# The down projection by four contraction chunks with seven block products, and all of up and gate by seven

## What was changed

- Up and gate: 29 units instead of 27, none of the eight plain steps at the end.
- Down: the contraction of 8192 is cut into four chunks of 2048. In each of the first three, the 16 tiles are done in four units of two pairs, with seven block products (8 matmuls each, two matrices per unit: 112 matmuls), and the partial results are added by VectorE into 32 fp32 tiles in SBUF (`acc`). The fourth chunk is plain, 16 matmuls for each of the 32 steps, and `residual` adds `acc` to it.
- Mixing: chunk 0 is mixed ahead of and inside the first down unit; chunk c+1 is mixed during units 1 to 3 of chunk c. Chunk 0 is loaded from DRAM in units 15 and 26 of up, with the last 16 steps scattered from SBUF; chunks 1 to 3 are loaded from DRAM, 4 MB each, into two alternating buffers.
- Down weights have two groups of four slots, then twenty slots in the last chunk.

```diff
-UNITS = 27
-HEAD, TAIL = 12, 120
+UNITS = 29
+HEAD = 12
+DOWN_UNITS = 12
+FAR = 112
...
+    for du in range(DOWN_UNITS):
+        c, m, e = du // 4, 4 * (du % 4), 14 * (UNITS + du)
+        unit_at.append(len(later))
+        later += [(dwd[m, c], pe_prod, e + 13), (dwd[m + 1, c], pe_prod, e + 11),
+                  (dwd[m + 2, c], pe_prod, e + 14), (dwd[m + 3, c], pe_prod, e + 12)]
+        slot_of += [4 * (du % 2) + k for k in range(4)]
...
+        def down_unit(du):
...
+            for a in range(2):
+                t.wait_ge(*landed9(at_n + 2 * a))
+                if du == 0:
...
+                    product(bX[a], raw[2 * a][:, 0:8, :], b11, True, lambda k: mix64(0, 16 + 8 * a + k))
+                else:
+                    t.wait_ge(ve_x21, 2 * du - 1 + a)
...
+                    product(bX[a], raw[2 * a][:, 0:8, :], b11, True)
+                step(a)
...
+                product(bZ[a], sums[:, 0, a], d1, True)
...
+                product(bX[a], sums[:, 1, a], d2, False)
...
+                product(bX[a], sums[:, 2, a], b12, False)
...
+                product(bZ[a], sums[:, 3, a], b22, False)
...
+                product(bX[a], raw[2 * a + 1][:, 8:16, :], d4, False)
...
+                product(bY[a], raw[2 * a][:, 8:16, :], b21, False)
...
-        for i in range(TAIL, 128):
-            plain(i)
...
+        for j in range(16):
+            mix64(0, j)
+        for du in range(DOWN_UNITS):
+            down_unit(du)
...
-            for v in range(64):
-                at_d = AT_D + 4 * m + v // 16
...
+            t.wait_ge(*landed9(AT_LAST + m))
+            for v in range(16):
+                mm = t.matmul(pU[d % 2], w93[slot_of[AT_LAST + m]][:, v, :], zs3[1][:, 16 * half + v, :],
+                              start=(v == 0), stop=(v == 15))
...
+        def gather(c, out, part):
+            if c == 0:
+                return v.tensor_copy(out=out[:, :], in_=part)
+            return v.tensor_tensor(out=out[:, :], in0=part, in1=out[:, :], op=ALU.add)
...
+            if du + 1 < DOWN_UNITS:
+                down_weight_sum(n + 1, 1)
...
+            v.tensor_tensor(out=acc[m][half][:, :], in0=pU[d % 2], in1=acc[m][half][:, :], op=ALU.add).then_inc(ve_pa, 1)
...
+        for c in range(1, 4):
+            if c >= 2:
+                y.wait_ge(pe_prod, 14 * (UNITS + 4 * (c - 1)))
+            for j, (half, kh) in enumerate(QUARTERS):
+                y.dma_start(out=zs3[c % 2][:, 16 * half + 8 * kh:16 * half + 8 * kh + 8, :],
+                            in_=zl[half][:, 16 * c + 8 * kh:16 * c + 8 * kh + 8, :]).then_inc(zl_in[j], 16)
```

More of the change, by code:

```diff
@@ L187, in up_sequence @@
 def up_sequence():
-    seq = [(m, 0) for m in range(6)] + [(4, 1), (5, 1)] + [(m, 1) for m in range(4)]
+    seq = [(m, half) for half in range(2) for m in range(6)]
     for n in range(UNITS):
@@ L192, in up_sequence, with evicted @@
         seq += [(m + 1, 1), (m, 1), (m + 1, 0), (m, 0)]
[L193 to L200, removed]
+    return seq
 UP_SEQ = up_sequence()
 UP_AT = {x: i for i, x in enumerate(UP_SEQ)}
-DN_SEQ = down_sequence()
-DN_AT = {x: i for i, x in enumerate(DN_SEQ)}
+DN_SEQ = [(m, half) for half in range(2) for m in range(16)]
+QUARTERS = [(0, 0), (1, 0), (1, 1), (0, 1)]
+def evicted(c, j):
+    if c == 0 and j < 16:
+        return j // 2 + 1
+    return 32 * c + j - 7
 def build_program():
@@ L262, in build_program @@
     xm = [at(f"xm{h}", (160 + 16 * h) * KB, 16 * 512, BF16) for h in range(2)]
-    zmix = [at(f"zmix{h}", 64 * KB * h, 64 * 512, BF16) for h in range(2)]
+    zset = [at(f"zset{k}", 32 * KB * k, 32 * 512, BF16) for k in range(2)]
+    acc = [[at(f"acc{h}_{m}", (104 + 2 * (2 * m + h) if 2 * m + h < 12 else 136 + 2 * (2 * m + h)) * KB, 512, F32)
+            for h in range(2)] for m in range(16)]
+    d1_t, d2_t, d4_t = [at(f"dsum{k}", (64, 72, 96)[k] * KB, 8 * 512, BF16) for k in range(3)]
+    du2_t = [at(f"du2_{k}", (200 + 2 * k) * KB, 512, F32) for k in range(2)]
     wgrp = [at(f"wgroup{k}", (128 + 16 * k) * KB if k < 2 else 48 * KB, 4 * 2048, BF16) for k in range(3)]
-    wslot12 = at("wslot12", 196 * KB, 2048, BF16)
+    wlast = at("wlast", 64 * KB, 8 * 2048, BF16)
     wsum = [at(f"wsum{k}", (64 + 16 * k) * KB, 4 * 2 * 1024, BF16) for k in range(2)]
@@ L273, in build_program @@
     z_t = [at(f"zt{k}", (194 + k) * KB, 512, BF16) for k in range(2)]
[L275 to L287, removed]
+    res2 = at("res2", 0, 32 * 512, BF16)
+    x2_t = [at(f"x2t{k}", (100 + k if k < 2 else 198 + k) * KB, 512, BF16) for k in range(4)]
+    sq_t = [at(f"sqt{k}", (102 + k if k < 2 else 200 + k) * KB, 512, BF16) for k in range(4)]
+    ident = at("ident", 204 * KB + 2432, 128, BF16)
+    mean_t = at("mean0", 96 * KB, 512, F32)
+    rstd_t = at("rstd0", 98 * KB, 512, F32)
+    sum_row, sq_row = at("sum_row", 128 * KB, 512, F32), at("sq_row", 130 * KB, 512, F32)
+    one_f = at("one_f", 204 * KB + 2752, 1, F32)
+    mean_k, var_k, rstd_k, bias_k = [at(f"small{k}", 204 * KB + 2784 + 32 * k, 4, F32) for k in range(4)]
     cst = at("cst", 204 * KB, 640, BF16)
@@ L326, in build_program @@
     wq_in = [sem(f"wq_in{k}") for k in range(WQ)]
-    wo_in = [sem(f"wo_in{m}") for m in range(16)]
+    w_in = [sem(f"w_in{k}") for k in range(20)]
     xr_in = [[sem(f"xr{h}_in{c}") for c in range(4)] for h in range(2)]
@@ L330, in build_program @@
     cz_out, cz_in = sem("cz_out"), sem("cz_in")
-    ring_in = [sem(f"ring{k}") for k in range(13)]
     zd_out = [sem("zd_out0"), sem("zd_out1")]
-    zl_in = [[sem(f"zl{h}_in{c}") for c in range(4)] for h in range(2)]
+    zl_in = [sem(f"zl_in{q}") for q in range(4)]
+    zl0_in = sem("zl0_in")
     x2_out = [sem("x2_out0"), sem("x2_out1")]
     y_out = sem("y_out")
-    x2_in = [sem("x2_in0"), sem("x2_in1")]
+    x2_in = [sem(f"x2_in{k}") for k in range(4)]
     zs_out = [sem("zs_out0"), sem("zs_out1")]
@@ L379, in build_program @@
     wg5 = [g.rearrange("p (a b c n) -> p a b c n", a=2, b=2, c=2) for g in wgrp]
-    wcol = [wgrp[k // 4][:, 2048 * (k % 4):2048 * (k % 4) + 2048] for k in range(12)] + [wslot12[:, :]]
+    wcol = [wgrp[k // 4][:, 2048 * (k % 4):2048 * (k % 4) + 2048] for k in range(12)] + \
+        [wlast[:, 2048 * k:2048 * k + 2048] for k in range(8)]
     w93 = [w.rearrange("p (k j) -> p k j", k=16) for w in wcol]
@@ L384, in build_program @@
     ts4 = tsum.rearrange("p (s k n) -> p s k n", s=4, k=8)
[L385 to L391, removed]
+    zs3 = [z.rearrange("p (s n) -> p s n", s=32) for z in zset]
+    res3 = res2.rearrange("p (m n) -> p m n", m=32)
+    ts_down = [x.rearrange("p (k n) -> p k n", k=8) for x in (d1_t, d2_t, d4_t)]
     later, tile_of, slot_of, unit_at = [], {}, [], []
@@ L403, in build_program @@
                   (dwg[m], pe_prod, e + 14), (dwg[m + 1], pe_prod, e + 12)]
[L404 to L410, removed]
+        slot_of += [4 * (n % 3) + k for k in range(4)]
+    for du in range(DOWN_UNITS):
[4 more added lines that the diff above has]
+        slot_of += [4 * (du % 2) + k for k in range(4)]
+    AT_LAST = len(later)
     for m in range(16):
-        later += [(dwd[m, kq], pe_dn, 4 * DN_AT[(m, 1)] + kq + 1) for kq in range(4)]
-    slot_of += [RING9[(n - AT_TAIL) % 9] for n in range(AT_TAIL, len(later))]
-    before_in_slot, loads_to, last_in = [], [0] * 13, [None] * 13
+        later.append((dwd[m, 3], pe_dn, 16 + m + 1))
+        slot_of.append(m if m < 8 else m + 4)
+    before_in_slot, loads_to, last_in = [], [0] * 20, [None] * 20
     for n, k in enumerate(slot_of):
@@ L439, in job @@
                 else:
-                    t.wait_ge(wo_in[m], 16)
+                    t.wait_ge(w_in[m], 16)
                     if m == 0:
@@ L616, in plain, with product @@
                     mix16(1, 4 * i + 2 + k // 8)
-        def product(out, weights, moving, first):
+        def product(out, weights, moving, first, between=None):
             for k in range(8):
@@ L622, in product @@
                               skip_group_check=True)
-            mm.then_inc(pe_prod, 1)
+                if k == 7:
+                    mm.then_inc(pe_prod, 1)
+                if between is not None:
+                    between(k)
         def unit(n):
@@ L661, in unit, with mix64 @@
             mix_h(i0 + 2)
+        def mix64(c, j):
+            half, kh = QUARTERS[j // 8]
+            slot = 16 * half + 8 * kh + j % 8
+            if c == 0:
+                if j == 0:
+                    t.wait_ge(zl0_in, 64)
+                    t.wait_ge(zs_out[0], 32 * (128 - FAR) // 2)
+                    t.wait_ge(zs_out[1], 32 * (128 - FAR) // 2)
+                if j < 2:
+                    t.wait_ge(sc_z, 127 + j)
+                elif j < 4:
+                    t.wait_ge(ve_c12, 2 * UNITS)
+                else:
+                    of = j - 4 if j < 18 else j - 2
+                    if of < 16 and of % 2 == 1:
+                        t.wait_ge(ve_mix, of // 2 + 1)
+                    else:
+                        t.wait_ge(sc_mix, evicted(0, of))
```

(312 more changed lines are left out.)

114 lines of the change are left out of this document (47 added, 67 removed).

## What the kernel has to compute

```python
# x: (4, 2048, 2048), segments of 1024 tokens
x = layernorm(x + attention(x) @ Wo.T)          # 32 heads, 8 KV heads, causal, segments of 1024
h = fwht(x * SU_ug) / 64                         # Walsh-Hadamard over 2048
up   = h @ W_up.T   * (Wscale_ug[:8192] * 64)    # W_up, W_gate: 8192 x 2048
gate = h @ W_gate.T * (Wscale_ug[8192:] * 64)
a = fwht(silu(gate) * up * SU_dp) / 64           # over 8192
x = layernorm(x + a @ W_down.T * (Wscale_dp * 64))   # W_down: 2048 x 8192
```

## Where the time went without the edit

| | |
|---|---|
| median of 3 runs | 1855.25 us (1852.81 to 1856.44) |
| the profiled execution: time, span of its slowest core | 1855.77 us, 1854.2 us |
| TensorE busy | 1763.9 us, 95%, 8680 matmuls |
| VectorE, ScalarE, GpSimd busy | 565.9, 571.1, 219.9 us |
| down matmuls (L744) | 1824 in the trace, 410.0 us busy |
| up and gate products (L621) | 35% of the chain that ended last |
| wait for `zmix<-zt` transfers | 4% of that chain |
| weight queue (software DMA) | 128.22 MB, 44.0% of 16 engines' span |

### Profiler output for the unedited kernel

The page is one execution under the profiler, slowest core; times in us unless marked ns, Lnnn a source line. Parts: engine busy times, 40 slices in busy tenths (PEclk is TensorE's granted clock), DMA queues, the critical chain, the costliest instruction groups (busy, mean ns, idle before and its releaser), DMA issues.

```text
span 1854.2 us, 24806 instructions; the slowest of 8 cores (1846.0 to 1854.2 us)
## 1 busy us (share of the span) xinstructions
PE 1763.9 (95%) x8680; PEld 773.1 (42%) x8680; DVE 565.9 (31%) x800; ACT 571.1 (31%) x895; POOL 219.9 (12%) x326
## 2 busy tenths in 40 slices
PE   6999999999999999999999999997589999999994
PEld 2433333444444444444444444442234444444442
DVE  0144343234634443444344444310251000000015
ACT  0277777655223333333333333320240000000001
POOL 3001100044720000000000000000000000000000
PEclk9999999999999999999999999998799999999997
DMA  9536741637494666655566665289904453543525
GB/s 147 85 46 100 107 69 53 155 53 134 99 168 81 106 111 111 108 101 99 101 107 111 114 104 102 54 151 221 192 4 77 77 100 68 89 89 69 100 43 182
DMA packets 82911, 189.60 MB, mean 102 GB/s; under 512 B 10504, under 2 KB 43400, under 8 KB 81832
## 3 DMA queue, kind: packets, MB, share of 16 engines
q0 software_dynamic: 39696, 128.22, 44.0%
q1 hardware_dynamic: 42016, 44.06, 8.7%
q10 hardware_dynamic: 1080, 15.73, 3.7%
HBM read 280.42 MB, written 28.32 MB: 167 GB/s over the span
## 4 chain that ended last, share of the span: by engine, by line
PE 86%; DMA 7%; DVE 2%; issue 2%; ACT 2%; POOL 1%; ACTq 0%; SPq 0%; DVEq 0%; POOLq 0%
PE ps L621 35%; PE ps L744 23%; PE ps L447 11%; DMA zmix<-zt 4%; PE ps L596 2%; PE ps L612 2%; PE ps L460 2%; PE ps L476 2%; DMA wkv<-wkv 2%; DVE zmix L1112 2%; PE ps L479 2%; PE ps L581 1%; PE ps L682 1%; PE ps L503 1%; PE ps L495 1%
## 5 line engine op out<-in xcount | busy, mean ns | idle before, releaser
L744 PE MATMUL ps<-zmix,wgroup 128*128 128x512 bf16 x1824 | 410.0, 380 | 0.9 <-DVE zmix L1112 0.9
L621 PE MATMUL ps<-tsum,wsum 128*128 128x512 bf16 x1296 | 284.1, 379 | 0.0
L744 PEld LDWEIGHTS ps<-zmix,wgroup 128*128 128x128 bf16 x1824 | 178.7, 98 | 218.1 <-issue 4.5
L621 PE MATMUL ps<-xm,wgroup 128*128 128x512 bf16 x864 | 195.3, 379 | 0.0
L621 PEld LDWEIGHTS ps<-tsum,wsum 128*128 128x128 bf16 x1296 | 126.8, 98 | 152.9
L796 ACT ACTIVATE e<-ps 128x1024 bf16<-128x1024 f32 x192 | 148.5, 809 | 62.3 <-PE ps L460 62.3
L917 ACT ACTIVATE sqt<-res 128x512 bf16<-128x512 bf16 x32 | 20.2, 631 | 401.8 <-DVE res L1118 401.8
L1118 DVE SCALAR_TENSOR_TENSOR res<-ps,fmisc,x2t 128x512 bf16<-128x512 f32 x32 | 24.0, 750 | 379.6 <-PE ps L744 379.4
L1047 DVE SCALAR_TENSOR_TENSOR hact<-ps,fmisc,silu 128x512 bf16<-128x512 f32 x74 | 55.5, 750 | 256.4 <-ACT silu L857 256.4
L848 ACT CAST zt<-ps 128x512 bf16<-128x512 f32 x128 | 74.8, 584 | 176.8 <-PE ps L581 97.5
L621 PEld LDWEIGHTS ps<-xm,wgroup 128*128 128x128 bf16 x864 | 84.5, 98 | 102.0
(11 more groups left out here) (135 smaller groups left out, 1758.6 us busy)
## 6 DMA issues: line engine op xcount, KB each, us to landing
wgroup<-wg POOLq DMA_DIRECT2D x64, 512.0 KB, 11.9
wgroup<-wu POOLq DMA_DIRECT2D x63, 512.0 KB, 7.9
wgroup<-wd POOLq DMA_DIRECT2D x57, 512.0 KB, 5.7
zscratch<-zt SPq DMA_DIRECT2D x120, 128.0 KB, 3.3
zmix<-zscratch ACTq DMA_DIRECT2D x8, 1920.0 KB, 45.2
wq<-wq POOLq DMA_DIRECT2D x16, 512.0 KB, 6.0
wo<-wo POOLq DMA_DIRECT2D x16, 512.0 KB, 10.0
r<-x SPq DMA_DIRECT2D x8, 1024.0 KB, 11.4
```

The costliest lines, as they stand in the source:

```text
L621: mm = t.matmul(out, weights[:, k, :], moving[:, k, :], start=(first and k == 0), stop=(k == 7), skip_group_check=True)
L744: mm = t.matmul(pU[d % 2], w93[slot_of[at_d]][:, v % 16, :], z3[half][:, v, :], start=(v == 0), stop=(v == 63))
```

## Measured

Faster: a run takes 3.1% less time than it did.

| | before | after |
|---|---|---|
| time | 1855.39 us (1852.81 to 1856.98) | 1797.67 and 1801.08 us |
| ratio | | 0.9688, 95% interval 0.9642 to 0.9733 |
| profiled execution: time, span of its slowest core | 1855.77, 1854.2 us | 1797.67, 1796.1 us |
| spans of the eight cores | 1846.0 to 1854.2 us | 1778.2 to 1796.1 us |
| TensorE busy, matmuls | 1763.9 us, 8680 | 1712.9 us, 8456 |

A forecast was written before the change was run, and what follows sets the result against it. TensorE was taken to bound the kernel: 1855.25 us less 48.3 of matmuls and 57.2 of stalls gives 1749.7, plus 29 of stalls put back makes 1779 us, 8 times in 10 between 1763 and 1803.

The forecast's parts named there:

- 224 matmuls that are no longer there: Up, gate and down: 224 fewer matmuls at 0.2158 us each, worth 48.3 us.
- The stalls: Rewritten stretch: 57.2 us lost before, all taken off, then 19, 8 and 2 us put back.
- change of stage, from up and gate to down: About 19 us of stall for activation, scatter, mixings around the first product and the first down weights.
- waits in the down units: Down units: 8 us for two weight buffers instead of three, with 4 MB of activations per chunk loading beside them.
- last chunk's start: End of down: 2 us of stall for the shorter last chunk.
- The last scatter of activations: Change of stage: 25.08 us before, to land in a few microseconds as most bulk load moves ahead.
- late first weights: Change of stage: first down weights enter a slot freed only one unit earlier; part of the 19 us.
- VectorE keeps up with adding the partial results: Down units: VectorE's 12 gathers and 4 weight sums take some 13 us of a unit's 24.2 us.
- 8 us for weights that load beside a chunk's 4 MB of activations: Down units: stall allowed because a load of 5.7 us undisturbed took 32.8 us beside bulk loads.
- The rival: Every down unit waits: 12 at 32.8 instead of 24.2 us, 103 us of stall, about 1872 us; slower: 0.04.
- The end, behind the last row sums, stays: End of kernel: bound by its output writes, so no change in its time.

## Review

### Why the prediction was right, and which terms were mis-sized

The forecast was 1779 us, in a range of 1763 to 1803 us; 1797.67 and 1801.08 us were measured, near the slow edge. Direction and mechanism were right; the stalls that stay were taken too small.

**The main cause is the 224 matmuls that are no longer there.** TensorE does one of 512 columns in 0.2158 us in either kernel, so they are worth 48.3 us of the 58 us gained. With an eighth block product put back into every down unit (192 matmuls) and everything else left, the kernel took 1827.9 us, 30 us more. That is 41.4 us of work less 11 us of waits that the longer units absorb. So the seven-product units are paced by TensorE, and some of what they save is given back in waits: net, those 192 matmuls are worth 30 us. The 32 matmuls saved in up and gate, and the order by chunks, were not tested alone.

**The stalls: the forecast took 57.2 us of them before and left 29; it was 48 us.** This is the step that failed: stalls were put back at too small a size. On the slowest core, the stretch from the first rewritten tile (1231.31 us) to the last row sums (1771.39 us) lasts 540.1 us; its 2279 matmuls are worth 491.8 us, so 48.3 us are lost. The same stretch before lost 58.3 us (598.5 us, counted to the same row sums at 1824.47 us, less 540.2 us). So the stalls shrank by 10 us, not by 28. Their parts, where TensorE waits and where its clock is slower behind a wait:

| term | forecast | measured, slowest core |
|---|---|---|
| change of stage, from up and gate to down | 19 us | 26.5: 7.6 in the last up unit, 1.8 for its last activation, 11.4 at the scatter, 5.7 in the first mixing |
| waits in the down units | 8 us | 13.3: two waits, 8.8 together, and 4.5 of slower clock behind them |
| last chunk's start | 2 us | 5.9: 4.1 of waiting, the rest slower clock |
| small ones, not named | 0 | 2.6 |

- *The last scatter of activations (SBUF to SBUF, in front of down) should land in a few microseconds*: 6.19 us, so yes. But TensorE waited 11.4 us there. The last cast in front of the scatter stood still for 4.82 us, because the store to DRAM that still read its buffer took 7.12 us while the second down unit's weights were loading. With the weights of the first two down units cut to an eighth, the time fell by about 10 us, the wait at the scatter from 11.4 to 6.1 us, and the wait of 6.4 us in the last up unit went. I had named the late first weights (a slot freed only one unit earlier), but not the store; the size was too small.
- *VectorE keeps up with adding the partial results*: yes. It waits for TensorE's products, except where weights are late.
- *8 us for weights that load beside a chunk's 4 MB of activations*: right in kind, 5 us too small. With the chunk loads started half a unit later, same bytes and buffers, those waits went and the kernel took 1789 us. The rival, that two weight buffers in place of three would make every down unit wait (about 1872 us), fell: on the slowest core TensorE waited behind two of the twelve.
- *The end, behind the last row sums, stays*: by and large. On the slowest core 29.7 us before are 24.7 us after, but the eight cores range from 24.7 to 30.1 us before (mean 27.4) and from 24.7 to 27.8 after (mean 26.1), so most of this 5.0 us is not shown to come from the change. It is made up for by 5.4 us by which this core reached the rewritten stretch later, 4.0 of them waits for the first weights at the very start, which the change does not touch. That the two cancel is luck.

The sum closes on the slowest core: +5.4 - 58.4 - 5.0 = -58.0 us, where 48.3 of the 58.4 are matmuls and the rest stalls.

**The metric is the slowest core, and the waits are not the same on all cores.** In the profiled runs, in each pair (0 and 1, 2 and 3, and so on) one core ends 12.8 to 15.9 us before the other, where pairs were within 5.7 us before. Core 6, at 1778.2 us, comes out where the forecast put the kernel: its rewritten stretch lost some 32 us. With most down weight loads, and the activation loads of chunks 2 and 3, cut to an eighth, the pairs were 6.3 to 10.0 us apart and the kernel took 1771.8 us. HBM Reference, section "Specifications (TRN2)", in the Trainium skill states that the two cores of a domain (a pair) share its bandwidth. The traces agree in that the cores of a pair part where both load most: in the down units that wait beside chunk loads, core 3 waits 8.8 us and core 2 3.8, core 7 7.7 and core 6 1.3. Which core falls behind changed from run to run. That HBM itself is what they share here was not tested apart from their DMA traffic.

### What to carry to other kernels

Fewer matmuls are worth their full time only while the loads still land inside the shorter units: look at what each load overlaps with, not at bytes per unit. Two bulk transfers that start at the same event may be moved apart at no cost: half a unit brought 8.5 us here. When a stall is forecast, follow also the small stores that free a buffer, add the slower clock behind the wait, and count it on the core that has the worst of it.

### What the runs showed of the hardware that was not expected

**A short wait costs more than itself.** The windows of core 3 after, around TensorE's longest wait in the down units, 5.1 us that end at 1448.48 (columns: stretch, us, busy time and count of PE, PEld, DVE, ACT, POOL, then granted clock, DMA share, GB/s):

```profile
1419.00:1444.00 25.00, 24.37 (x113) 10.84 (x111) 11.15 (x11) 2.31 (x4) 2.27 (x6) 1.00 0.95 220
1444.00:1460.00 16.00, 11.52 (x42) 4.74 (x43) 9.60 (x12) 3.32 (x6) 0.97 (x2) 0.79 0.90 182
```

The granted clock falls from 1.00 to 0.79 in the mean of the second stretch, so in part of it the engine ran at 1.2 in place of 2.4 GHz, and the first product behind the wait took 3.57 us where 1.73 is usual. The next mixing and product took 0.43 and 2.39 us for 0.22 and 1.73. In all, 5.1 us of waiting cost 7.8. TensorE: Matmul & The Clock Gate in the Trainium skill, section "What's actually happening", gives these two levels, one for an idle and one for a busy engine. The durations agree: about twice the usual right behind the wait, and the usual again two products later.

**Bulk loads share the engines, and the weights pay.** The DMA engines are 0.95 busy in the first stretch above. In 1415 to 1470 us of core 3 after, the issues read (count, KB each, median us to landing):

```profile
wgroup<-wd POOLq DMA_DIRECT2D x8, 512.0 KB, 12.5
zset<-zscratch SPq DMA_DIRECT2D x4, 1024.0 KB, 21.6
```

The medians hide what made TensorE wait: the last load of the first group of four took 23.76 us. With the chunk loads half a unit later it took 12.4 us, and the chunk loads themselves land in 10.6 us (core 7, the same stretch):

```profile
wgroup<-wd POOLq DMA_DIRECT2D x8, 512.0 KB, 11.4
zset<-zscratch SPq DMA_DIRECT2D x4, 1024.0 KB, 10.6
```

DMA: Bandwidth & Descriptors in the Trainium skill, section "Queues, rings and completion order", states that each engine takes turns between queues by packets. The trace agrees as far as both kinds of load were in flight and both were late; the turns themselves no row shows. Small transfers pay too: a scatter of 16 KB landed 2.0 to 2.1 us after its issue just ahead of the second unit's weight loads (1281 to 1288 us, core 3 after), and 5.9 to 7.1 us beside them (1290 to 1297 us).
